# A two-layer decoder with routed experts: routing in single steps, expert weights held stationary, GpSimd copying the second expert matrix

### What does this kernel compute?

```python
def moe_mlp(x, router_w, w1, w2):            # layer 0, K = 2 of E = 8, F = 256
    probs = softmax(xf @ router_w)
    rw, sel = top_k(probs, K); rw = rw / rw.sum(-1)
    h = gelu(einsum('nc,ecf->enf', xf, w1e))
    y_all = einsum('enf,efc->nec', h, w2e)
    return (take(y_all, sel) * rw).sum(1)

def _moe(x, ...):                            # layer 1, one of E = 4, F = 512
    h = layernorm(x); idx = argmax(h @ router_w)
    gate, value = split(h @ expert_wv[idx])
    return x + (silu(gate) * value) @ expert_proj[idx]
```

### Which lines change?

It has four parts. (1) The routing is no longer three stages ("choose", "ranked", "places") that VectorE runs in one go, but one stage for each operation, set one by one into the timetable; the two halves of the scores get stages of their own in the same way; and the wait for the collected rows moves to the last step of the routing. (2) The timetables of A, B, C and the expert phases are new. (3) In the expert phases the up product has the expert's weights stationary and the rows moving, so that it comes out transposed, and the stage "hid" (transposes on TensorE and a copy on ScalarE) is gone. (4) GpSimd reads the expert's number too and copies the second matrix; ScalarE, in VectorE's place, copies the slot's result out of PSUM.

```diff
-        ("choose", 0, dict(dve=74.154)),
-        ("ranked", 0, dict(dve=75.388, pe=74.394)), ("places", 0, dict(dve=81.922)),
-        ("scatter", 0, dict(pool=86.023)), ("scatter", 1, dict(pool=107.868)), ("scatter", 2, dict(pool=117.436)),
-        ("scatter", 3, dict(pool=141.747))],
+        ("most", 0, dict(dve=64.533)),
+        ("below", 0, dict(dve=65.070)), ("base", 3, dict(pool=65.371)), ("mark", 0, dict(dve=65.613)),
...
+        ("ranks", 0, dict(act=73.728, pe=70.187)), ("ranked", 0, dict(dve=73.314, pe=70.495)),
...
+        ("rows_out", 0, dict(dve=114.569)), ("scatter", 0, dict(pool=121.474)), ("scatter", 1, dict(pool=128.385)),
+        ("scatter", 2, dict(pool=134.129)), ("scatter", 3, dict(pool=134.534))],
     PH_M0: [
-        ("load", 0, dict(sp=0.00)), ("rows", 0, dict(pe=3.39, act=3.81)), ("weights", 0, dict(dve=2.84)),
-        ("up", 0, dict(pe=4.83, act=5.91)), ("hid", 0, dict(pe=6.73, act=6.94)),
-        ("down", 0, dict(pe=8.29, dve=9.64)), ("store", 0, dict(sp=10.34))],
+        ("load", 0, dict(sp=0.000)), ("rows", 0, dict(pe=2.000, act=3.330)), ("up", 0, dict(pe=4.134, act=5.733)),
+        ("weights", 0, dict(dve=4.159, pool=4.159)), ("down", 0, dict(pe=5.768, act=7.704)), ("store", 0, dict(sp=8.004))],
...
-BEAT = {PH_A: 17.500, PH_M0: 2.176, PH_Q: 3.800, PH_B: 8.300, PH_C: 14.000, PH_M1: 3.724, PH_O: 2.200}
+BEAT = {PH_A: 15.000, PH_M0: 1.600, PH_Q: 3.800, PH_B: 8.300, PH_C: 12.000, PH_M1: 2.900, PH_O: 2.200}
...
+            def slots(phase, weights_there, names):          # GpSimd
...
+                    e = pool.value_load(slot_i[0:1, bass.ds(r * G + t, 1), 1], min_val=0, max_val=m["E"] - 1)
+                    if not (isinstance(r, int) and r == 0):
+                        pool.wait_ge(S["slot_ps"][t], counter(phase, r - 1)("slot_ps", 0, "y"))
+                        hold(t)
+                    nc.gpsimd.tensor_copy(expert_w[:, t, up:up + F], m["w2"][:, bass.ds(e * F, F)])\
+                        .then_inc(S["pool_x"][t], 1)
...
                     if name == "up":                         # TensorE
...
-                        for i in range(up // min(up, 512)):
-                            n = min(up, 512)
-                            last = nc.tensor.matmul(bank[2 * t + i][:, 0:n], hT[:, t],
-                                                    expert_w[:, t, i * n:(i + 1) * n], start=True, stop=True)
+                        for i in range(up // P):
+                            last = nc.tensor.matmul(bank[2 * t + i // 4][:, i % 4 * P:(i % 4 + 1) * P],
+                                                    expert_w[:, t, i * P:(i + 1) * P], hT[:, t], start=True, stop=True)
...
-                    if name == "hid":
+                    if name == "down":
...
+                        pe.wait_ge(S["pool_x"][t], at("pool_x"))
                         for i in range(F // P):
-                            last = nc.tensor.transpose(lo(t)[:, i * P:(i + 1) * P], big[:, t, i * P:(i + 1) * P],
-                                                       ident[:, :])
...
-            def routing(phase, r, name):                     # VectorE
+            def routing(phase, r, name, s_):
...
-                def link(ins):
-
-                    ins.then_inc(route, 1)
-                    v.wait_ge(route, route_at(phase, r, n[0]))
-                    n[0] += 1
...
+                place = STEPS[phase].index((name, s_))
+                if place > 0:
+                    v.wait_ge(route, route_at(phase, r, place - 1))
...
-                        nc.vector.tensor_copy(expert_w[:, t, 0:up], m["w1"][:, bass.ds(e * up, up)])
-                        nc.vector.tensor_copy(expert_w[:, t, up:up + F], m["w2"][:, bass.ds(e * F, F)])\
-                            .then_inc(S["slot_y"][t], 1)
+                        nc.vector.tensor_copy(expert_w[:, t, 0:up], m["w1"][:, bass.ds(e * up, up)])\
+                            .then_inc(S["slot_w"][t], 1)
```

More of the change, by code:

```diff
@@ L94 @@
     "logits": {PH_A: seq(1), PH_Q: seq(1), PH_C: seq(1)},
-    "slot_ps": {PH_M0: seq(1, "rows", "up", "hid", "y"), PH_M1: seq(1, "rows", "up", "hid", "y")},
-    "slot_act": {PH_M0: seq(1, "rows", "act", "hid"), PH_M1: seq(1, "rows", "act", "hid")},
-    "slot_y": {PH_M0: seq(1, "weights", "y"), PH_M1: seq(1, "weights", "hid", "y")},
+    "slot_ps": {PH_M0: seq(1, "rows", "up", "y"), PH_M1: seq(1, "rows", "up", "y")},
+    "slot_act": {PH_M0: seq(1, "rows", "act"), PH_M1: seq(1, "rows", "act")},
+    "slot_w": {PH_M0: seq(1, "weights"), PH_M1: seq(1, "weights", "hid")},
+    "slot_y": {PH_M0: seq(1), PH_M1: seq(1)},
     "loaded": {PH_A: seq(2), PH_Q: seq(1), PH_C: seq(2), PH_O: seq(1)},
@@ L107 @@
 DMA = ("loaded", "stored", "gathered", "slot_in", "slot_out")
-ROUTE = {PH_A: 25, PH_C: 13}
-CHOSEN = {PH_A: 11, PH_C: 5}
-RANKED = {PH_A: 12, PH_C: 6}
+PICK = ("most", "below", "mark", "first", "sole")
+COUNT = (("keep_rows", 0), ("count", 0), ("taken", 0), ("taken_bf", 0), ("rows_out", 0))
+STEPS = {
+    PH_A: (*((n, 0) for n in PICK), ("strike", 0), *((n, 1) for n in PICK), ("chosen", 0), ("ranked", 0),
+           ("odds", 0), ("share", 0), ("rest", 0), ("keep_w", 0), ("own_row", 0), ("at_row", 0), ("own_row", 1),
+           ("at_row", 1), *COUNT),
+    PH_C: (*((n, 0) for n in PICK), ("chosen", 0), ("ranked", 0), ("own_row", 0), ("at_row", 0), *COUNT),
+}
+ROUTE = {phase: len(steps) for phase, steps in STEPS.items()}
+CHOSEN = {phase: steps.index(("chosen", 0)) for phase, steps in STEPS.items()}
+RANKED = {phase: steps.index(("ranked", 0)) for phase, steps in STEPS.items()}
+SECOND = STEPS[PH_A].index(("most", 1))
 TABLE = {PH_M0: 28, PH_M1: 28 + 9 + 24}
@@ L152 @@
     PH_A: [
[L153 to L175, removed]
@@ L176 @@
-        ("norm", 3, dict(pool=70.502)), ("base", 3, dict(pool=71.331)), ("ranks", 0, dict(pe=71.750, act=74.887)),
-        ("store", 0, dict(sp=72.331)), ("collect", 0, dict(act=73.408)), ("choose", 0, dict(dve=74.154)),
-        ("ranked", 0, dict(dve=75.388, pe=74.394)), ("places", 0, dict(dve=81.922)),
-        ("scatter", 0, dict(pool=86.023)), ("scatter", 1, dict(pool=107.868)), ("scatter", 2, dict(pool=117.436)),
-        ("scatter", 3, dict(pool=141.747))],
+        ("load", 0, dict(sp=0.000)), ("stats", 0, dict(dve=2.000, pool=13.215)),
@@ new lines @@
+        ("rows", 0, dict(pe=7.222, act=13.728)), ("project", 0, dict(pe=11.311, act=16.447)),
+        ("scores0", 0, dict(pe=13.283)), ("scores1", 0, dict(pe=13.341)), ("norm", 0, dict(pool=13.491)),
+        ("own", 0, dict(dve=15.341)), ("base", 0, dict(pool=15.926)), ("shift0", 0, dict(dve=16.024)),
+        ("shift1", 0, dict(dve=16.537)), ("softmax0", 0, dict(act=17.719)),
+        ("turn0", 0, dict(pe=18.655, act=21.088)), ("softmax1", 0, dict(act=19.384)),
+        ("turn1", 0, dict(pe=19.519, act=23.156)), ("weigh", 0, dict(pe=21.608, dve=21.496)),
@@ new lines @@
+        ("turn_o", 0, dict(pe=24.305, act=27.277)), ("output", 0, dict(pe=24.744, dve=27.976)),
+        ("stats", 1, dict(dve=28.722, pool=31.818)), ("rows", 1, dict(pe=29.513, act=32.237)),
+        ("project", 1, dict(pe=30.776, act=34.054)), ("own", 1, dict(dve=31.121)), ("shift0", 1, dict(dve=32.846)),
+        ("norm", 1, dict(pool=33.275)), ("scores0", 1, dict(pe=33.773)), ("scores1", 1, dict(pe=33.997)),
+        ("shift1", 1, dict(dve=35.270)), ("turn0", 1, dict(pe=35.733, act=39.317)),
@@ new lines @@
+        ("softmax0", 1, dict(act=36.283)), ("turn1", 1, dict(pe=36.654, act=39.423)),
+        ("base", 1, dict(pool=38.500)), ("softmax1", 1, dict(act=38.566)),
+        ("weigh", 1, dict(pe=39.578, dve=42.324)), ("turn_o", 1, dict(pe=40.257, act=44.441)),
+        ("output", 1, dict(pe=41.437, dve=45.338)), ("stats", 2, dict(dve=45.548, pool=50.089)),
+        ("own", 2, dict(dve=46.702)), ("rows", 2, dict(pe=48.077, act=49.038)),
+        ("project", 2, dict(pe=48.694, act=49.826)), ("scores0", 2, dict(pe=49.831)),
@@ new lines @@
+        ("scores1", 2, dict(pe=49.956)), ("norm", 2, dict(pool=50.177)), ("shift0", 2, dict(dve=51.172)),
+        ("shift1", 2, dict(dve=51.802)), ("turn0", 2, dict(pe=54.680, act=59.426)),
+        ("turn1", 2, dict(pe=54.799, act=59.738)), ("softmax0", 2, dict(act=55.829)),
+        ("weigh", 2, dict(pe=56.860, dve=60.603)), ("softmax1", 2, dict(act=57.942)),
+        ("turn_o", 2, dict(pe=59.888, act=61.867)), ("output", 2, dict(pe=59.926, dve=61.104)),
+        ("stats", 3, dict(dve=61.118, pool=65.473)), ("router", 0, dict(pe=64.613, dve=63.852)),
@@ new lines @@
+        ("router_rows", 0, dict(pe=64.233, act=64.473)), ("most", 0, dict(dve=64.533)),
+        ("below", 0, dict(dve=65.070)), ("base", 3, dict(pool=65.371)), ("mark", 0, dict(dve=65.613)),
+        ("norm", 3, dict(pool=66.188)), ("store", 0, dict(sp=66.371)), ("first", 0, dict(dve=66.648)),
+        ("sole", 0, dict(dve=66.667)), ("strike", 0, dict(dve=66.964)), ("most", 1, dict(dve=68.349)),
```

(189 more changed lines are left out.)

78 lines of the change are left out of this document (21 added, 57 removed).

### Where does the old version spend its time?

The page is one execution under the profiler, slowest core; times in us unless marked ns, Lnnn a source line. Parts: engine busy times, 40 slices in busy tenths (PEclk is TensorE's granted clock), DMA queues, the critical chain, the costliest instruction groups (busy, mean ns, idle before and its releaser), DMA issues.

```text
span 2076.1 us, 47099 instructions
## 1 busy us (share of the span) xinstructions
PE 1621.4 (78%) x15534; PEld 1145.4 (55%) x15534; DVE 1381.5 (67%) x3920; ACT 945.0 (46%) x2410; POOL 946.5 (46%) x1823
## 2 busy tenths in 40 slices
PE   4998988988889937766636888858889888875970
PEld 2666666666666625545534666636666565553650
DVE  2585767757677643336677999957777888854641
ACT  2464545645555415541134777624444444432430
POOL 4454645647556440018842444414454556531017
PEclk9996878869788658995555555558876989866995
DMA  4000000000000002222200000000000000001113
GB/s 153 6 13 15 17 15 18 17 12 21 17 19 14 13 24 62 70 65 67 66 21 1 1 0 0 1 16 15 13 17 20 16 20 20 10 11 36 41 49 103
DMA packets 92770, 57.79 MB, mean 28 GB/s; under 512 B 15456, under 2 KB 89056, under 8 KB 92128
## 3 DMA queue, kind: packets, MB, share of 16 engines
q1 hardware_dynamic: 86496, 43.32, 7.2%
q0 software_dynamic: 6144, 12.60, 2.0%
HBM read 33.19 MB, written 22.68 MB: 27 GB/s over the span
## 4 chain that ended last, share of the span: by engine, by line
PE 54%; POOL 15%; issue 11%; DVE 8%; ACT 4%; SPq 4%; DMA 2%; DVEq 0%; POOLq 0%; ACTq 0%
PE bank L987 11%; PE bank L1011 10%; PE bank L1001 9%; POOL big L682 4%; PE bank L936 4%; PE bank L1080 3%; POOL rstd L602 3%; PE bank L1020 2%; PE bank L929 2%; PE bank L959 2%; POOL h L608 2%; PE bank L1095 2%; POOL unused_pool L592 2%; PE bank L1145 2%; PE bank L960 2%
## 5 line engine op out<-in xcount | busy, mean ns | idle before, releaser
L1001 PE MATMUL bank<-ident,big 128*128 128x128 f32 x1408 | 273.5, 337 | 27.6 <-ACT big L800 25.1
L599 POOL TENSOR_TENSOR veps<-mv,eps 128x1 f32<-128x1 f32 (+1 forms) x256 | 49.4, 193 | 509.1 <-DVE mv L1199 501.2
L1011 PEld LDWEIGHTS bank<-vb,big 128*64 128x64 f32 x5632 | 237.9, 174 | 77.8 <-issue 45.2
L1011 PE MATMUL bank<-vb,big 128*64 128x18 f32 (+1 forms) x5632 | 259.1, 240 | 23.8 <-ACT big L809 12.5
L1231 DVE TENSOR_REDUCE rmax<-bank 128x8 f32<-128x512 f32 (+1 forms) x320 | 202.2, 632 | 107.9 <-PE bank L987 106.0
L809 ACT ACTIVATE big<-bank 128x512 f32<-128x512 f32 (+1 forms) x384 | 208.7, 558 | 118.8 <-PE bank L1001 115.6
L987 PE MATMUL bank<-kown,qk 32*64 32x256 f32 (+1 forms) x2560 | 236.3, 445 | 26.2 <-DVE kown L1215 7.4
L800 ACT ACTIVATE big<-big 128x512 f32<-128x512 f32 (+1 forms) x384 | 224.7, 590 | 46.9 <-DVE big L1233 42.0
L1001 PEld LDWEIGHTS bank<-ident,big 128*128 128x128 f32 x1408 | 205.6, 175 | 56.7 <-ACT big L800 40.3
L1233 DVE TENSOR_TENSOR big<-bank,rmax 128x512 f32<-128x512 f32 (+1 forms) x320 | 204.2, 638 | 11.0
L592 POOL TENSOR_TENSOR unused_pool<-eps 128x1 f32<-128x1 f32 x412 | 81.3, 197 | 195.9 <-DMA scratch_out<-o 133.3
(11 more groups left out here) (268 smaller groups left out, 3572.1 us busy)
## 6 DMA issues: line engine op xcount, KB each, us to landing
h<-scratch_rows SPq DMA_DIRECT2D x108, 64.0 KB, 1.7
scratch_out<-o SPq DMA_DIRECT2D x108, 64.0 KB, 1.6
scratch_mid<-xres SPq DMA_DIRECT2D x96, 64.0 KB, 1.6
xin<-scratch_mid SPq DMA_DIRECT2D x96, 64.0 KB, 1.8
ctxin<-in_ctx SPq DMA_DIRECT2D x64, 64.0 KB, 1.9
w_f_w<-in_f_w SPq DMA_DIRECT2D x3, 1024.0 KB, 7.0
xin<-in_x SPq DMA_DIRECT2D x32, 64.0 KB, 1.8
w_f_wv<-in_f_wv SPq DMA_DIRECT2D x1, 2048.0 KB, 7.6
```

What stands on the lines that cost most here:

```text
L1001: last = nc.tensor.transpose(bank[2 * t + n][:, c * P:(c + 1) * P], P_(t)[:, j * P:(j + 1) * P], ident[:, :])
L1011: last = nc.tensor.matmul(lo(t)[64 * b:64 * b + 64, j * W:(j + 1) * W], PT(t)[:, j * P + 64 * b:j * P + 64 * b + 64], vb[:, b, j], start=T ...
```

### What were the times without the change?

| | us |
|---|---|
| median of 3 runs | 2069.83 (2066.19 to 2073.96) |
| the profiled execution, its own time | 2077.91 |
| span of the profile | 2076.1 |
| PE busy | 1621.4 (78%) |
| DVE busy | 1381.5 (67%) |
| POOL busy | 946.5 (46%) |
| ACT busy | 945.0 (46%) |
| mean granted TensorE clock | 0.746 of full speed |

### What was predicted before the run?

It took TensorE as the limit in the last expert phase and attentions, and the load-to-store path in the first expert phase; 2070 - 10 - 22 - 35 - 28 = 1975 us, range 1895 to 2055.

### What happened to the run time?

Slower: a run takes 1.2% more time than it did.

The changed kernel takes 2094.45 us (median of 4 runs, 2082.41 to 2099.23), the kernel before 2068.01 us beside it: a ratio of 1.0119, 95% interval 1.0064 to 1.0175. It is slower, by about 1.2%. The profiled execution took 2082.41 us, with a span of 2080.7 us and a mean clock of 0.739.

The account below looks back on a forecast made before the run.

Parts of the forecast that it names:

- The last expert phase, "10 us off": TensorE-limited last expert phase: up product 0.14 us more, transposes 0.41 less; net 0.27 us x 36 slots, about 10 us off.
- The first expert phase, "22 us off": First expert phase: two transposes and a ScalarE copy leave the load-to-store path; 1.6 us per slot against 1.91, 22 us off.
- Layer 0's attentions, "35 us off": Phase A: single routing steps remove TensorE's wait (20.6 us in 6 waits) for VectorE's late output; 35 us off.
- Layer 1's quantised attention, "nothing": Phase B: no time was counted off.
- Phase C, "28 us off": Phase C: TensorE busy 382 of 430 us, so at most about 11% is waiting, apart from clock gains; 28 us off.
- a worse fit of the order: Both attention phases, 1030 us: misplaced steps hold all four lanes; 8% more, 82 us, giving about 2120 us; slower 0.12.

Follow-up runs that it names:

- the four experiments: Four runs changing only phase C of the changed kernel: old order 2022.74 us; gaps filled with transposes 2021.46; one stage moved 2035.59; same transposes where no gap was 2132.22.

### Why was the prediction wrong?

It said 1975 us, faster by 4.6%, and gave only 0.18 to anything but a faster kernel; the kernel became slower by 1.2%. The main cause is phase C (cross-attention, convolution and causal attention of layer 1), which went from 529.9 to 599.8 us.
The steps, one by one:

- **The last expert phase, "10 us off": right in kind, low in size.** The phase lost 15.8 us. With the weights stationary the 16 instructions of the up product take 1.79 us, not the 1.86 us that I took from the down product, the four transposes that went had taken 0.44 us and not 0.41, and a slot takes 2.79 in place of 3.16 us, 36 x 0.37 = 13.3 us.
- **The first expert phase, "22 us off": wrong.** It lost 7.7 us. I read the recurring landing of a slot's rows as the end of a path that the removed transposes and copy lay on. The traces show SyncE issuing a load and a store per slot at nearly the same pace in both kernels, four slots in 7.65 us before and 7.37 us after, without a listed wait for another engine in the steady part of either. So what left the path was not what set the pace; I had forecast 6.4 us for four slots. That SyncE's own instructions set it is read from this; no run with fewer of them was made.
- **Layer 0's attentions, "35 us off": right in size by luck, for the reason given did not hold.** They lost 31.8 us (19.5 to 38.2 us in the traces of the four experiments, which leave them alone). I said that TensorE's wait of 20.6 us, once per group of tiles, was VectorE being late with its output, and that routing in single steps takes it away. In each of the six waits VectorE had finished that output 3.0 to 4.9 us before TensorE went on, and the changed kernel has such a wait of 20.9 us at another instruction. What did change there is the clock, 0.90 in place of 0.81, with TensorE's busy share nearly as it was (501 of 570 us against 535 of 600). That the new order raised the clock here by smaller or other gaps is likely after what C showed, and was not tested.
- **Layer 1's quantised attention, "nothing":** it and the phase ahead of it lost 10.5 us, with the quantised attention at 0.50 of the clock before and after; why was not looked into.
- **Phase C, "28 us off": this is the step that failed.** I took TensorE's 11% of idle time as the whole of what a new order could win or lose, "apart from what a higher clock gives", and left that part out of the sum. The mean clock of 0.82 in the profile before already said that over a third of the phase, (1 - 0.82)/0.5 = 36%, ran at half the clock. By an estimate from these numbers, up to half of 36% of 430 us, or 77 us, hung on the clock there, against 48 us of idle time, so the larger term was the clock, and it could go either way: it fell to 0.70, and the phase became 69.9 us longer. I had named a worse fit of the order as the way to the other side, with 8% on both attention phases and 2120 us; the loss came as 13% in one of them, and not as stages held up but as TensorE slowed down.

With C put back on its old order, and all the rest of the change kept, the kernel took 2022.74 us, a ratio of 0.9823 (0.9741 to 0.9905) to the kernel before. So the other parts of the change together are a gain of about 2%, which the order of one phase turned into a loss. What stays open is which property of the gaps makes the clock fall: with the transposes in, a tile that stayed at 2.4 GHz still had four gaps, of 0.21 to 0.56 us.

### What carries over to other kernels?

Where the mean granted clock of a phase lies between 0.50 and 1.00, an order of stages is to be judged by the clock that it keeps: TensorE's busy share can stay the same (382 and 379 of 430 us here), and the sum of its waits can even point the wrong way, while its instructions take longer. Compare the instructions done per microsecond, or the busy time of an engine whose instructions do not change, and look at the clock in steps of 2 us. A few useless matmuls in a gap of half a microsecond are a cheap test of whether a phase suffers from this, and here also a remedy, but moving one stage, so that the largest gap does not open, gave most of the same: 49.4 of 69.2 us.

### What did the runs show of the hardware that was not expected?

- Gaps of at most 0.60 us, four in a tile and 1.63 us in sum, were followed by half the clock for most of the tile, and 11 transposes of about 0.11 us, put into three of them, brought phase C from 599.8 to 530.6 us. A tile with these transposes had four gaps left, 1.44 us in sum, and kept the full clock; what tells the two apart was not found.
- In one traced tile of the changed kernel TensorE was busy 1.91 to 2.00 of 2 us at half the clock, and 1.36 to 1.57 at the full clock, where it waited for other engines; the phase settled at neither level.
- A float32 product with 128 columns and its own weights for each instruction ran at 1.79/16 = 0.112 us per instruction, nearly as fast per column as the 512-column ones with few weight loads (1.72/16 = 0.108 us per 128 columns): the 16 weight loads in place of 4 cost 0.07 us per slot.
